# Mixture-of-experts phase: preparation steps split in two, down-product waits per PSUM bank and per operand part, and a loop body of four tiles

**Trace summary.** How to read it: one execution, slowest core, us unless ns; L and a number is a source line. 1 busy time by engine, 2 the same in 40 slices (tenths; PEclk the granted TensorE clock), 3 DMA queues, 4 the chain that set the end, 5 groups by cost and what they waited for, 6 DMA issues and landing times. The chain is left out here.

```text
span 4677.7 us, 113482 instructions
## 1 busy us (share of the span) xinstructions
PE 4271.4 (91%) x39303; PEld 3779.4 (81%) x39304; DVE 3164.5 (68%) x11534; ACT 2182.3 (47%) x5451; POOL 1537.8 (33%) x1546
## 2 busy tenths in 40 slices
PE   4999999999799999737999786999979999999999
PEld 4999999999688888626888676888868888888887
DVE  4555555555477777465777586999967777777776
ACT  2656665665477776101222243888843333323232
POOL 2222222222355555202665354888830000000000
PEclk9999999999899999556999898999989999999999
DMA  2000000000122221401332221222220000000000
GB/s 75 23 26 20 20 24 24 20 20 21 51 62 61 61 61 48 149 1 58 94 86 52 60 67 63 72 79 80 68 76 19 12 17 10 19 10 19 10 14 10
DMA packets 192363, 206.11 MB, mean 44 GB/s; under 512 B 18304, under 2 KB 180496, under 8 KB 192016
## 3 DMA queue, kind: packets, MB, share of 16 engines
q1 hardware_dynamic: 172656, 160.84, 11.4%
q0 software_dynamic: 19456, 41.96, 3.6%
HBM read 144.01 MB, written 58.72 MB: 43 GB/s over the span
## 5 line engine op out<-in xcount | busy, mean ns | idle before, releaser
L407 POOL TENSOR_TENSOR xattn_prob<-xattn_prob,xattn_nmax 128x512 f32<-128x512 f32 x512 | 528.9, 1050 | 314.4 <-DVE xattn_nmax L587 314.4
L587 DVE CUSTOM_DVE_ANT_0 xattn_prob<-xattn_s,xattn_maskadd 128x128 f32<-128x128 f32 x2048 | 453.7, 284 | 21.6 <-PE xattn_s L464 10.4
L874 ACT ACTIVATE attn_prob<-attn_prob,attn_nmax 128x128 f32<-128x128 f32 x1024 | 397.1, 397 | 17.8 <-DVE attn_nmax L914 17.8
L2304 ACT ACTIVATE moe_hT<-moe_h 128x512 fp32r<-128x512 f32 x272 | 171.9, 632 | 494.3 <-DVE moe_h L2391 494.3
L2406 DVE SCALAR_TENSOR_TENSOR moe_acc<-moe_d,moe_comb,moe_acc 128x256 f32<-128x256 f32 x960 | 396.7, 475 | 0.0
L548 ACT ACTIVATE xattn_probT<-xattn_t 128x512 f32<-128x512 f32 x512 | 306.1, 598 | 188.5 <-PE xattn_t L472 184.4
L772 POOL TENSOR_TENSOR attn_prob<-attn_prob,attn_rinv 128x512 f32<-128x512 f32 x256 | 259.7, 1041 | 400.2 <-DVE attn_rinv L920 400.2
L2264 PE MATMUL moe_d<-moe_wdown_high,moe_hT 128*128 128x256 f32 x1088 | 314.1, 289 | 32.9 <-DVE moe_acc L2406 31.6
L538 ACT ACTIVATE xattn_prob<-xattn_prob 128x512 f32<-128x512 f32 x512 | 322.3, 630 | 26.0 <-POOL xattn_prob L407 26.0
L472 PE MATMUL xattn_t<-ident,xattn_prob 128*128 128x128 f32 x2048 | 324.7, 281 | 4.9 <-ACT xattn_probT L548 4.5
L2393 DVE TENSOR_TENSOR moe_hT_lo<-moe_h,moe_hT 128x512 fp32r<-128x512 f32 x272 | 188.4, 692 | 189.8 <-ACT moe_hT L2304 189.8
(11 more groups left out here) (353 smaller groups left out, 13429.2 us busy)
## 6 DMA issues: line engine op xcount, KB each, us to landing
xattn_cs<-ctx SPq DMA_DIRECT2D x64, 256.0 KB, 3.1
x_after_xattn<-xattn_xout SPq DMA_DIRECT2D x128, 128.0 KB, 2.0
expert_w_full<-L_ffn_W SPq DMA_DIRECT2D x16, 1024.0 KB, 6.5
attn_xs<-x SPq DMA_DIRECT2D x32, 256.0 KB, 2.7
attn_xres<-x SPq DMA_DIRECT2D x64, 128.0 KB, 2.1
x_after_attn<-attn_xout SPq DMA_DIRECT2D x64, 128.0 KB, 1.7
xattn_xs<-x_after_attn SPq DMA_DIRECT2D x32, 256.0 KB, 3.2
xattn_maskraw<-mask_Bx1xSxS_ik SPq DMA_DIRECT2D x64, 128.0 KB, 2.5
```

Of the source, the lines that this page charges most:

```text
L407: nc.gpsimd.tensor_tensor(prob[g][:, hs, :], prob[g][:, hs, :], nmax[g][:, hs].unsqueeze(2).to_broadcast([P, 4, P]), ALU.subtract).then_in ...
L587: nc.vector.tensor_tensor_reduce(out=prob[g][:, head, :], in0=s_ps[g % 2][head // 4][:, P * (head % 4):P * (head % 4) + P], in1=maskadd[u] ...
L874: nc.scalar.activation(prob[g][:, head, :], prob[g][:, head, :], ACT.Exp, scale=-1.0, bias=nmax[g][:, head:head + 1], accum_out=rsum[g][:, ...
```

**Timings so far.**

| what | value |
|---|---|
| time, median of 3 | 4678.58 us (4677.4 to 4682.27) |
| the profiled execution | 4679.38 us, span 4677.7 us |
| granted TensorE clock, 4000 to 4400 us | 1.00 |
| busy in 4000 to 4100 us | PE 97.34, DVE 73.31, ACT 30.77, POOL 2.83 us |
| starts of successive matmuls in GU, in DN | 0.23 us, 0.12 us apart |
| GU and DN steps in the phase | 272 each |

**Computes.**

```python
xf = layernorm(x).reshape(-1, 256)
logits = _l2norm(xf) @ _l2norm(gate_w).T
scores = jax.nn.sigmoid(logits)
topk_scores, topk_idx = jax.lax.top_k(scores, 8)
topk_w = topk_scores / jnp.sum(topk_scores, axis=-1, keepdims=True)
combine = jnp.sum(jax.nn.one_hot(topk_idx, 16) * topk_w[..., None], axis=1)
g = jnp.einsum('nd,edh->neh', xf, w_gate)
u = jnp.einsum('nd,edh->neh', xf, w_up)
y = jnp.einsum('neh,ehd->ned', jax.nn.silu(g) * u, w_down)
routed = jnp.einsum('ned,ne->nd', y, combine)
shared = jax.nn.silu(xf @ sw_gate) * (xf @ sw_up) @ sw_down
x = x + (routed + shared).reshape(64, 128, 256)
```

**Change tried.**

- The steps that take the statistics of the next tile (LN1) and that make its low part (XS) are cut into two each (LN1 and LNB, XS and XSB). The preparation has twelve steps where it had ten, spread over as many more experts.
- VectorE counts the accumulator up twice in each DN, once for each PSUM bank. TensorE waits for the first bank's count ahead of the first bank's matmuls and for the second's ahead of the second's.
- DN on TensorE begins once the high part of the hidden product is there; the wait for the low part stands ahead of the first matmul that reads it. GU waits for the whole hidden product of two experts ago, not for its low part.
- The loop body has four tiles and runs three times.

```diff
-        AHEAD = ("LN1", "LNV", "LN2", "LN3", "XT", "XS", "RT", "RTS", "RTK", "RTC")
+        AHEAD = ("LN1", "LNB", "LNV", "LN2", "LN3", "XT", "XS", "XSB", "RT", "RTS", "RTK", "RTC")
...
-        body = tile(1, True, True) + tile(0, True, True)
-
-        first = tile(0, False, True) + body
-        turns = (NT - 4) // 2
+        pair = tile(1, True, True) + tile(0, True, True)
+
+        first = tile(0, False, True) + pair
+        body = pair + pair
+        turns = (NT - 4) // 4
...
-                        wait(pe, s_h, wk.count(k, -1))
+
+                        wait(pe, s_hwhole, wk.count(k, -1))
...
-                        pe.wait_ge(s_h, wk.count(k, 1))
-                        wait(pe, s_acc, wk.count(k))
+                        pe.wait_ge(s_hhigh, wk.count(k, 1))
                         for b in range(Q):
+                            if b % 2 == 0:
+
+                                wait(pe, s_acc, wk.count(k, -1, 2) + (b // 2 + 1))
                             for n, (h, w) in enumerate(((hT, wd_hi), (hT, wd_lo), (hT_lo, wd_hi))):
+                                if b == 0 and n == 2:
+                                    pe.wait_ge(s_h, wk.count(k, 1))
                                 mm = nc.tensor.matmul(dps[b // 2][:, D * (b % 2):D * (b % 2) + D], h[j][:, P * b:P * b + P].bitcast(F32R),
                                                       w[:, e, :].bitcast(F32R), start=(n == 0), stop=(n == 2))
                         mm.then_inc(s_dn, 1)
...
-                        for b in range(Q):
+                        for b in range(2):
+                            nc.vector.bn_stats(stats[:, b, :], xs[u][:, b, :])
+                    elif k == "LNB":
+                        u = s[1]
+                        for b in range(2, Q):
                             ins = nc.vector.bn_stats(stats[:, b, :], xs[u][:, b, :])
                         link(wk, ins, 1)
...
-                    elif k == "XS":
+                    elif k in ("XS", "XSB"):
                         u = s[1]
...
+                        c = 0 if k == "XS" else 1
+                        dve.wait_ge(s_xhi, wk.count(k, 0, DC) + (c + 1))
+
+                        dve.wait_ge(s_xtc, wk.count(k, 0, DC) + (c + 1))
+                        ins = nc.vector.tensor_tensor(xnT_lo[u][:, c, :].bitcast(F32R), xps[c][:, :], xnT_hi[u][:, c, :], ALU.subtract)
+                        if c == DC - 1:
+                            ins.then_inc(s_xparts, 1)
...
                             for b in range(Q):
                                 ins = nc.vector.scalar_tensor_tensor(acc[u][:, b, :], dps[b // 2][:, D * (b % 2):D * (b % 2) + D],
                                                                      comb[u][:, b, e:e + 1], base[:, b, :], ALU.mult, ALU.add)
+                                if b % 2:
+                                    ins.then_inc(s_acc, 1)
```

More of the change, by code:

```diff
@@ L2133, in moe_phase @@
         pre = [(k, 0) for k in AHEAD]
-        pre[4:4] = [("SPW", 1)]
-        pre[2:2] = [("SPW", 0)]
-        body = tile(1, True, True) + tile(0, True, True)
-        first = tile(0, False, True) + body
-        turns = (NT - 4) // 2
+        pre[5:5] = [("SPW", 1)]
+        pre[3:3] = [("SPW", 0)]
+        pair = tile(1, True, True) + tile(0, True, True)
+        first = tile(0, False, True) + pair
+        body = pair + pair
+        turns = (NT - 4) // 4
         last = tile(1, True, False)
         post = [("DN", 1, X - 1)]
-        LINKS = {"LN1": 1, "LNV": 1, "RT": 2, "RTS": 2, "RTK": 2, "RTC": 3}
+        LINKS = {"LNB": 1, "LNV": 1, "RT": 2, "RTS": 2, "RTK": 2, "RTC": 3}
         parity = lambda u, e: (u + e) % 2
@@ L2159, in emit @@
                         u = s[1]
-                        wait(sp, s_acc, wk.count("DN", -X))
+                        wait(sp, s_acc, wk.count("DN", -X, 2))
                         sp.dma_start(xs[u][:, :, :], token_rows(x_in, wk.count("LN1", 0, Q), Q)).then_inc(s_x[u], 16)
@@ L2197, in emit @@
                         u = s[1]
-                        pool.wait_ge(s_acc, wk.count(k, 1))
+                        pool.wait_ge(s_acc, wk.count(k, 1, 2))
                         pool.sem_inc(s_fence, 1)
@@ L2399, in emit @@
                         else:
-                            wait(dve, s_acc, wk.count(k))
+                            wait(dve, s_acc, wk.count(k, 0, 2))
                         dve.wait_ge(s_dn, wk.count(k, 1))
@@ L2411, in emit @@
                                                               acc[u][:, 2 * j:2 * j + 2, :].rearrange("p b d -> p (b d)"), ALU.add)
-                        ins.then_inc(s_acc, 1)
+                                ins.then_inc(s_acc, 1)
                     ran(wk, s)
```

**Effect.** Faster: a run takes 0.8% less time than it did.

The kernel after takes 4642.89 us (median of 6 runs, 4640.68 to 4646.49) against 4679.32 us for the kernel before (6 runs): a ratio of 0.992, 95% interval 0.991 to 0.9931, or 36.4 us less. The profiled execution has a span of 4644.8 us, against 4677.7 us before.

What follows compares the result with a forecast made beforehand. The prediction took TensorE at full clock to set the pace, losing time only behind VectorE's additions and at loop jumps. Its terms, 4678.6 - 28 - 7 + 5, gave 4649 us; it predicted 4648 us, range 4634 to 4668.

Steps and rivals of the forecast that it cites:

- TensorE paces the phase and loses time behind VectorE's additions and at the jumps: MoE phase: TensorE at full clock sets the pace; additions held the down product 65 times, 29.1 us idle.
- 0.16 us for each stop: Down product: each stop drains the pipe, a start 0.37 us late showing 0.21 idle; 40 us in all.
- The wait per bank leaves 12 us of the 40: Down product: waiting for the first bank ends 0.82 us sooner; 12 us of 40 stay, gain 28 us.
- the halved statistics: Down product: the largest regular stop, 0.75 us idle, follows the whole statistics step, now halved; no gain of its own stated.
- The step that failed: MoE phase: TensorE loses time only behind VectorE's four additions, 40 us in all, and where the loop jumps back.
- The lag adds up over the routing steps and gets the bank's 0.82 us once: Routing steps: they follow one another, VectorE's lag adds up, and 0.82 us is given once per run of them.
- Three jumps fewer give 7 us: Loop: jumping back costs 2.1 us (10.7 over 5) and a drain; three fewer jumps give 7 us.
- High and low waited for apart gives nothing: Down product: splitting high from low waits gives nothing, since the additions follow the low part on VectorE and end last.
- 544 waits more cost 5 us: Down product: two more waits in each, a satisfied one costing 0.01 us; 544 of them cost 5 us.
- The strongest way to the other side: Down product: each wait, even satisfied, costs a whole 0.12 us step, 65 us for 544; 4709 us; slower: chance 0.07.
- The gain of 30 us: Whole kernel: 28 us from late starts and 7 from jumps, less 5 for added waits, from 4678.6 to 4649 us.

**Why the prediction was right in its time and wrong in whom it credited.**

The prediction was 4648 us with a range of 4634 to 4668; the kernel took 4642.9 us. The main cause of the outcome is that TensorE starts its down product late far less often: the late starts, counted as steps beyond the usual 0.23 us, fell from 42.8 to 13.1 us, and three jumps of the loop fewer gave 5.3 us. Together that is 35.0 of the 35.8 us by which the MoE phase grew shorter. Two parts of the change do this together, the wait per PSUM bank and the halving of the steps for the next tile. The wait per bank alone, put on the kernel before, gave 11 us; the halved pieces and the larger loop body without it gave 19.6 us. The halved pieces were not run alone, nor was either of the two halved steps.

- **TensorE paces the phase and loses time behind VectorE's additions and at the jumps: right for the kernel before.** The prediction added to the idle shown 0.16 us for each stop, since the pipe drains; it had 40 us. The steps between starts give 42.8.
- **The wait per bank leaves 12 us of the 40: near as a count, wrong as a cause.** The kernel after has 13.1 us of late starts. But the prediction put the whole gain of 28 us down to this wait, with the halved statistics as a remark. The wait per bank alone, put on the kernel before, took the late starts down by 25 us and the time by only 11 us (4668.6 against 4679.6). With it undone and all else kept the kernel took 4661.0 us, so it is worth 18 us there.
- **The step that failed: that TensorE loses time only behind the additions and at the jumps, so that a late start taken away is time gained.** With whole pieces it was not. TensorE, no longer held at the down product, came to the routing product before VectorE had made the whole low part of the next tile, and started it 0.37 us late in each tile. Behind seven of these (four in the run with the bank waits alone) its granted clock fell to half, 0.51 over 3.3 us in one of them. The kernel after with both pieces whole took 4665.6 us, 22.7 us more. With only an empty step put between the whole low part and the routing product, it was 4651.9 us, and the waits and all seven falls were gone. So some 14 of those 22.7 us were the place of the routing product, and 9 us the size of the pieces. The forecast gave the halves nothing of their own, and a wait per bank that is worth 11 us alone got 28: that the sum came within 5 us of the measured time is in part luck.
- **The lag adds up over the routing steps and gets the bank's 0.82 us once: right in kind.** The three late starts of 0.31, 0.62 and 0.56 us in a run of routing steps became two of 0.3 and 0.46, so 0.7 to 0.8 us were given and not three times 0.8. The halves have little part in it: with them, but with one wait for both banks, the three are 0.17, 0.6 and 0.54 us.
- **Three jumps fewer give 7 us: 5.3 by the steps.** The two that stay cost more, 3.3 and 2.9 us for 2.1 to 2.6. The forecast also left out the clock behind them: the lower level took another 4.4 us behind the two and 1.7 behind the five, so in these two executions the jumps gave 2.6 us in all. Undoing the larger body alone lengthened the phase by 7.4 us and the time by 8.6, with 2.2 us more of the lower clock behind the jumps in it.
- **High and low waited for apart gives nothing: right.** Joined again, 4643.9 us and 12.8 us of late starts. On VectorE the additions follow the low part, so they always end last.
- **544 waits more cost 5 us: too dear.** The 0.01 us for a satisfied wait was read from one step between rounded times, 0.13 for 0.12; the 235 such steps of the kernel before, ahead of a gate product, have a mean of 0.120. The inside of the down product lost 5.0 us before and 5.0 after. In it the step behind the second bank's first matmul grew, from 0.120 to 0.130 us in the mean, by real waits in 36 of the products, and the step behind the first matmul shrank, from 0.143 to 0.131, with the late starts. The strongest way to the other side, a whole step of 0.12 us lost at each wait and 4709 us, did not come: the median step is 0.11 to 0.12 us at every place inside the down product.

The gain of 30 us came out as 36.4: 1.7 us more from the late starts, 1.7 less from the jumps, and 5 from waits that cost nothing make 35; the last down product's 0.8 us brings the phase to 35.8.

**What to carry to other kernels.**

When an engine stops waiting at one place, look up what it reaches next and whether that is ready: here 25 us of waits taken away gave 11 us, until the producer of the next operand was cut in two, and only its second half stood right ahead of the product that needs it. Several short waits close together, with small matmuls among them, can also cost the clock, so read the granted clock over a few us behind them. Measure TensorE's losses by the distance between starts, since the idle shown understates a late start (0.21 us for 0.37) and misses small ones altogether.

**What the runs showed of the hardware that was not expected.**

- The granted TensorE clock fell from 1.00 to 0.51 for about 3.3 us after short waits of 0.25, 0.07 and 0.37 us within 2.3 us, followed by 16 small matmuls that took 1.8 us. It did so behind 7 of the 15 routing products in one run and behind 4 of 15 in another. In the first run these waits are the same to 0.01 us at 12 of the 15, and the clock fell behind 5 of them. Why there and not at the others, no run here tells.
- A jump of the loop left TensorE without a matmul for 2.0 to 3.3 us, and the clock was lower behind some: behind both in the kernel after, one of five before, four of five with the body of two tiles, none of two with the whole pieces, none of five with the bank waits alone. In the kernel after (start us, us, instruction, idle before):

```profile
3950.92 0.28 PE L2270 MATMUL moe_d<-moe_wdown_high,moe_hT_lo 128*128 128x256 f32 x1
3954.37 0.79 PE L2255 MATMUL moe_g<-moe_xnT_hi,moe_wgate_high 128*128 128x512 f32 x1 [3.17 <-issue]
3954.96 0.63 PE L2255 MATMUL moe_g<-moe_xnT_lo,moe_wgate_high 128*128 128x512 f32 x1
```

  The first matmul behind the jump starts 3.45 us after the last one ahead of it, and the next is a record of 0.63 us, the lower clock. What sets the length of a jump was not tried.
- A wait on a semaphore that is already satisfied, in the middle of matmuls that start 0.12 us apart, cost under 0.01 us: the steps onto the two matmuls that have a new wait ahead of them grew by 0.001 us in the mean, to 0.119 and 0.120.
